# An earlier context load and a GpSimd subtraction in an attention block loop

## The diff under test

SyncE asks, at the head of step b, for block b+3, once the low part of block b+1, which stood in that buffer, is made; block 2 is asked for ahead of the loop. The four subtractions of a step move from VectorE's program to GpSimd's, each behind the same wait for ScalarE's piece. The second path of the kernel (`again`), which this input does not take, gets the same.

```diff
--- before.py
+++ after.py
@@ -377,14 +377,25 @@
                              max_dram.rearrange("(o h t) q -> o h (t q)", o=1, t=QT)).then_inc(max_placed, 16)
                 stack_keys(r, (0, 0), 1)
 
-                def move_block(b, first, last, load):
+                def load_context(b):
+
+                    sp.wait_ge(ctx_lo_done, CT * (r.count(b) - 1))
+                    sp.dma_start(staging[:, b[1]], ctx_rows(b)).then_inc(ctx_loaded[b[1]], 16)
+
+                def move_block(b, load):
                     if load:
-                        sp.wait_ge(ctx_lo_done, CT * (r.count(b) + 1))
-                        sp.dma_start(staging[:, b[1]], ctx_rows(after(b, 2))).then_inc(ctx_loaded[b[1]], 16)
-                    if not last:
-                        for two in range(G // 2):
-                            stack_keys(r, after(b), two)
-                over_blocks(sp, move_block)
+                        load_context(after(b, 3))
+                    for two in range(G // 2):
+                        stack_keys(r, after(b), two)
+
+                load_context((1, 0))
+                move_block((0, 0), True)
+                with sp.Fori(0, LOOPS - 1) as i:
+                    move_block((i, 1), True)
+                    move_block((i + 1, 0), True)
+                move_block((LOOPS - 1, 1), True)
+                move_block((LOOPS, 0), False)
+                move_block((LOOPS, 1), False)
                 sp.wait_ge(ctx_lo_done, CT * (r.past + NB))
                 sp.dma_start(wo_sb, wo_d.rearrange("(c p) n -> p c n", p=P)).then_inc(tail_loaded["wo"], 16)
 
@@ -459,6 +470,16 @@
                     pool.tensor_tensor(c_sb[:, b[1], 1, c], staging[:, b[1], c], c_sb[:, b[1], 0, c].bitcast(F32),
                                        ALU.subtract).then_inc(ctx_lo_done, 1)
 
+            def split_blocks(r):
+
+                def split_block(b, first, last, load):
+                    if load:
+                        for c in range(CT):
+                            pool.wait_ge(ctx_hi_done, CT * (r.count(b) + 2) + c + 1)
+                            pool.tensor_tensor(c_sb[:, b[1], 1, c], staging[:, b[1], c],
+                                               c_sb[:, b[1], 0, c].bitcast(F32), ALU.subtract).then_inc(ctx_lo_done, 1)
+                over_blocks(pool, split_block)
+
             pool.wait_ge(ones_set, 1)
             split(first_run, (0, 0))
             pool.wait_ge(wv_hi_done, 1)
@@ -472,6 +493,7 @@
             pool.memset(acc, 0.0).then_inc(acc_zeroed, 1)
             pool.wait_ge(sampled, G)
             split(first_run, (0, 1))
+            split_blocks(first_run)
 
             with general_path(pool):
                 pool.wait_ge(tail_loaded["wup"], 16)
@@ -491,6 +513,7 @@
                 pool.wait_ge(ones_row_set, 2)
                 split(again, (0, 0))
                 split(again, (0, 1))
+                split_blocks(again)
 
 
             def lo_part(name, lo, w, hi, n=1):
@@ -1135,12 +1158,6 @@
             def attend(r):
                 v.wait_ge(acc_zeroed, r.before + 1)
 
-                def context_lo(b, c):
-
-                    v.wait_ge(ctx_hi_done, CT * (r.count(b) + 2) + c + 1)
-                    v.tensor_tensor(c_sb[:, b[1], 1, c], staging[:, b[1], c], c_sb[:, b[1], 0, c].bitcast(F32),
-                                    ALU.subtract).then_inc(ctx_lo_done, 1)
-
                 def sum_block(b, first, last, load):
                     for s in range(SLOTS):
                         sum_exps(r, b, s, first)
@@ -1148,8 +1165,6 @@
                             value(r, after(b), s // KT, None if first else b, 6)
                         if s % KT == KT - 1 and not last:
                             key_lo(r, after(b), s // KT, 7)
-                        if s % KT == KT - 1 and load:
-                            context_lo(b, s // KT)
                 over_blocks(v, sum_block)
 
             def finish(r):
```

## The computation

```python
def _L0_xattn_ref(q, k, v, w_q, b_q, w_k, b_k, w_v, b_v, w_o, b_o):
    ...
    qh = _split_heads(q @ w_q.T + b_q)
    kh = _split_heads(k @ w_k.T + b_k)
    vh = _split_heads(v @ w_v.T + b_v)
    d_k = qh.shape[-1]
    scores = jnp.einsum('bhqd,bhkd->bhqk', qh, kh) / jnp.sqrt(jnp.float32(d_k))
    attn = jax.nn.softmax(scores, axis=-1)
    out = jnp.einsum('bhqk,bhkd->bhqd', attn, vh)
    ...
    return out @ w_o.T + b_o
...
x = x + _L0_xattn_ref(_layernorm(x, axis=-1), ctx_1024, ctx_1024, ...)
x = x + _L0_attn_ref(_layernorm(x, axis=-1), ...)
x = x + _L0_ffn_ref(_layernorm(x, axis=-1), ...)
```

## The kernel as it stood

| | before |
|---|---|
| median of 3 runs | 2219.5 us |
| the profiled execution: its own time | 2219.89 us |
| its span in the trace | 2218.3 us |
| TensorE (PE) busy | 2070.7 us (93%) |
| VectorE (DVE) busy | 1519.5 us (68%) |
| ScalarE (ACT) busy | 1071.1 us (48%) |
| GpSimd (POOL) busy | 135.7 us (6%) |
| chain that ended last: PE / SyncE's queue / DMA / DVE / ACT | 57% / 16% / 11% / 7% / 6% |
| ScalarE's wait for the context load, L928 | 200.5 us in 46 waits |
| TensorE (matmuls) waiting for ScalarE's exponentials, L594 | 55.2 us in 93 waits |
| context load, issue to landing | 4.8 us |

### Its profile

The page is one execution under the profiler, slowest core; times in us unless marked ns, Lnnn a source line. Parts: engine busy times, 40 slices in busy tenths (PEclk is TensorE's granted clock), DMA queues, the critical chain, the costliest instruction groups (busy, mean ns, idle before and its releaser), DMA issues.

```text
span 2218.3 us, 40235 instructions
## 1 busy us (share of the span) xinstructions
PE 2070.7 (93%) x15011; PEld 1582.7 (71%) x15011; DVE 1519.5 (68%) x1548; ACT 1071.1 (48%) x1266; POOL 135.7 (6%) x47
## 2 busy tenths in 40 slices
PE   6999999999999999999999999999999999993977
PEld 5777777777777777777777777777777777761965
DVE  5666676676666776666767667676766767677766
ACT  2444554555554555555555545555554545552540
POOL 5100000000000000000000000000000000003661
PEclk8999999999999999999999999999999999995978
DMA  5444443444334444344433444334433444354120
GB/s 164 110 105 104 117 102 87 120 104 109 105 96 116 104 107 105 93 120 104 104 104 96 121 104 101 104 97 123 104 96 104 102 123 103 94 164 154 77 76 10
DMA packets 111653, 234.74 MB, mean 106 GB/s; under 512 B 20065, under 2 KB 21761, under 8 KB 104321
## 3 DMA queue, kind: packets, MB, share of 16 engines
q1 hardware_dynamic: 111618, 234.29, 40.2%
HBM read 77.95 MB, written 0.54 MB: 35 GB/s over the span
## 4 chain that ended last, share of the span: by engine, by line
PE 57%; SPq 16%; DMA 11%; DVE 7%; ACT 6%; issue 3%; ACTq 0%; DVEq 0%
PE ps L567 19%; SPq L366 15%; PE ps L564 13%; PE ps L594 11%; DMA staging<-in_ctx 10%; PE ps L606 8%; ACT arena L899 4%; DVE k_split L1101 2%; ACT k_split L906 1%; PE ps L782 1%; PE ps L838 1%; DVE arena_r L1281 1%; PE ps L760 1%; DVE ctx_split L1095 1%; DMA arena<-in_wq 1%
## 5 line engine op out<-in xcount | busy, mean ns | idle before, releaser
L1116 DVE TENSOR_TENSOR arena<-arena 128x1024 f32<-128x1024 f32 x784 | 960.4, 1225 | 349.5 <-ACT arena L899 307.9
L899 ACT ACTIVATE arena<-ps 128x1024 f32<-128x1024 f32 x784 | 757.1, 1024 | 460.3 <-PE ps L594 379.8
L567 PE MATMUL ps<-ctx_split,w_split 128*128 128x512 f32 x2352 | 584.4, 398 | 0.0
L564 PE MATMUL ps<-w_split,ctx_split 128*128 128x512 f32 x2352 | 570.2, 391 | 0.0
L594 PEld LDWEIGHTS ps<-q_stack,k_stack 97*128 97x128 f32 x3136 | 412.1, 190 | 178.6 <-ACT arena L899 86.6
L594 PE MATMUL ps<-q_stack,k_stack 97*128 97x256 f32 x3136 | 476.2, 292 | 56.0 <-ACT arena L899 55.2
L567 PEld LDWEIGHTS ps<-ctx_split,w_split 128*128 128x128 f32 x2352 | 439.5, 193 | 84.8
L564 PEld LDWEIGHTS ps<-w_split,ctx_split 128*128 128x128 f32 x2352 | 428.5, 188 | 81.2
L606 PE MATMUL ps<-arena 128*32 128x256 f32 x6272 | 379.9, 382 | 0.0
L606 PEld LDWEIGHTS ps<-arena 128*32 128x32 f32 x6272 | 183.3, 109 | 169.4 <-issue 67.7
L906 ACT ACTIVATE k_split<-ps,small 128x512 fp32r<-128x512 f32 x196 | 135.0, 689 | 297.9 <-PE ps L567 297.9
(11 more groups left out here) (203 smaller groups left out, 624.5 us busy)
## 6 DMA issues: line engine op xcount, KB each, us to landing
k_stack<-k_split SPq DMA_DIRECT2D x1176, 128.0 KB, 2.4
staging<-in_ctx SPq DMA_DIRECT2D x49, 1024.0 KB, 4.8
wup<-in_wup SPq DMA_DIRECT2D x1, 4096.0 KB, 16.1
wgate<-in_wgate SPq DMA_DIRECT2D x1, 4096.0 KB, 14.2
wdown<-in_wdown SPq DMA_DIRECT2D x1, 4096.0 KB, 24.6
wup<-in_wproj SPq DMA_DIRECT2D x2, 2048.0 KB, 10.3
wgate<-in_wproj SPq DMA_DIRECT2D x1, 2048.0 KB, 8.0
oproj<-in_oproj SPq DMA_DIRECT2D x1, 2048.0 KB, 13.4
```

Of the source, the lines that this page charges most:

```text
L564: mm = pe.matmul(ps[:, bank, :], c_sb[:, b[1], s, c, n * P:(n + 1) * P], w_sb[:, 2 + w, c, :], start=(i == 0), stop=(i == len(terms) - 1))
L567: mm = pe.matmul(ps[:, bank, :], w_sb[:, w, c, n * P:(n + 1) * P], c_sb[:, b[1], s, c, :], start=(i == 0), stop=(i == len(terms) - 1))
L899: act.activation(probs[:, s % 4], ps[:, 2 * (s % 2):2 * (s % 2) + 2, :], ACT.Exp, scale=SCALE).then_inc(exp_done, 1)
L1116: v.tensor_tensor(acc[:, HG * g:HG * (g + 1), :], acc[:, HG * g:HG * (g + 1), :], probs[:, s % 4], ALU.add).then_inc(summed, 1)
```

## Forecast, written ahead of the run

TensorE was taken to bound the block loop nearly everywhere, except where ScalarE waits for the context load. 2219.5 - 90 (that wait) + 4 (lowered clock kept) + 1 (late GpSimd piece) = 2134.5 us, range 2124 to 2160.

## Timing with the edit

The edit saved 4.1% of the run time.

| | before | after |
|---|---|---|
| median | 2219.23 us (2218.13 to 2221.45, 4 runs) | 2129.01 us (2128.8 to 2129.42, 4 runs) |
| ratio, 95% interval | | 0.9592 [0.9576, 0.9609] |
| the profiled execution's span | 2218.3 us | 2127.7 us |
| TensorE busy | 2070.7 us (93%) | 2032.7 us (96%) |
| ScalarE's wait for a loop's context load | 200.5 us in 46 waits | none |

The kernel is 90.2 us faster. First the page of the kernel after: its chain of waits and two of its costly groups (busy us, mean ns, then idle time just before and its releaser).

What follows compares the result with a forecast made beforehand.

Steps and rivals of the forecast that it cites:

- A quiet quarter of a step (from one run of 32 weighted-sum matmuls to the next) takes 9.46 us by TensorE alone, and nothing new will bound it: In the block loop, TensorE limits nearly everywhere; a quarter without a wait takes 9.46 us, four take 37.84 us.
- 1.95 us in each of 46 steps, 90 us, goes: In the loop, loads come 39.79 us apart against 37.84 us for four quiet quarters; the difference, 90 us in all, goes.
- Some stretches at a lowered clock stay, 4 us: In the loop, short stretches at lower granted clock (0.96 in about eight 40 us slices) may partly stay; 4 us kept.
- GpSimd hands the fourth piece over 0.03 us late in each step, 1 us: At each step's head, TensorE waits 0.03 us for GpSimd's last piece of 1.28 us; 47 steps, 1 us added.
- VectorE's relief buys nothing: In the loop, freeing VectorE of four pieces gains no time, since VectorE does not bound a quarter.
- a GpSimd piece grows beside a busy VectorE, and TensorE waits at the head of each step: Pieces take 3.5 us, not 1.28; TensorE waits 2.0 us a step, 94 us, ending about 2228 us; slower overall: 0.03.

## Looking back

### Why the prediction was right, and what it mis-sized

**The main cause.** In the kernel before, ScalarE split a context block as soon as SyncE had issued its load, behind twelve copies. It waited for the load for 200.5 us in 46 steps, and TensorE, which waits for ScalarE's exponentials, stopped. Now the load goes out at the same point of SyncE's order, but for the block after: it is issued 38 us before its first reader (1019.55 against 1057.63), and the wait is none. With the earlier load alone, VectorE still subtracting, the kernel took 2127.43 us; with GpSimd's subtractions alone it took 2218.99 us, no change. The full change took 2129.01 us against 2219.23. So the place of the load in SyncE's order is the whole of the gain.

**"A quiet quarter of a step (from one run of 32 weighted-sum matmuls to the next) takes 9.46 us by TensorE alone, and nothing new will bound it": right.** After the change every quarter takes 9.46 us, and TensorE is busy 40.00 of each 40 us.

**"1.95 us in each of 46 steps, 90 us, goes": right.** It was worked out from the distance between loads. Its two parts are now measured apart. ScalarE can be 2.66 us late before TensorE loses time: two quarters of before lost 2.10 and 1.26 us for waits of 4.73 and 3.93 us, and with the load issued only three copies earlier a wait of 3.70 us cost 1.07 us; the 38 steps of before without a lowered clock all give 2.64 to 2.67 us. The mean wait of before, 200.5 / 46 = 4.36 us, therefore cost 1.70 us, 78 us in all. The rest was clock. In eight steps TensorE ran slow right behind such a pause. One of them, in the kernel before (the pause and the matmuls behind it, then a stretch with its granted clock third from the end):

```profile
994.72 0.73 PE L594 MATMUL ps<-q_stack,k_stack 97*128 97x256 f32 x4 [1.30 <-ACT arena L899]
...
996.22 4.50 PE L567 MATMUL ps<-ctx_split,w_split 128*128 128x512 f32 x12
```

```profile
996.80:1000.10 3.30, 3.30 (x10) 2.56 (x9) 3.20 (x4) 0.64 (x1) 0.00 (x0) 0.50 0.00 0
```

In seven of the eight, twelve matmuls took about 4.50 us like these instead of 2.91, 1.6 us more; behind the first pause the slow stretch was spread over two groups and cost 1.2 us. That is 12 us. The two parts make 90 us, and 90.2 were measured.

**"Some stretches at a lowered clock stay, 4 us": wrong, the step that was mis-sized.** None stayed in the loop. They came only with the pauses. In the kernel before and in the one with GpSimd's part alone, TensorE paused before the scores for 1.1 to 1.4 us (2.1 the first time) in every other step and for 0.6 to 1.0 us in the steps between. Each of the eight groups of slow matmuls of either kernel stood behind one of the 23 longer pauses, and the other 15 had none behind them. With the fourth piece made twice, pauses of 0.99 and 1.07 us at the steps' heads brought none, and those of the kernel with the load three copies earlier none either. Its longest was 1.16 us, while a pause of 1.14 us with GpSimd's part alone had a slow group behind it. The Trainium skill ("TensorE: Matmul & The Clock Gate", Part 1) says that the clock is either full or half and follows how busy TensorE has been; the trace agrees so far as those groups go, with a granted clock of 0.50 there and a 128x512 matmul of up to 632 ns instead of about 390. What makes one pause bring a lowered clock and the next not isn't settled here.

**"GpSimd hands the fourth piece over 0.03 us late in each step, 1 us": wrong by that 1 us.** The piece took 1.28 us, as forecast, and was ready 0.13 us ahead in each of the 47 steps. This term and the one before it are 5 of the 5.5 us by which the forecast, 2134.5 us, was too high.

**"VectorE's relief buys nothing": right.** The four pieces of each step cost VectorE 128.6 us in all before, and the kernel without them is no faster, with the late load (2218.99) or with the early one (2129.01 against 2127.43 with VectorE's pieces kept).

**The rival, "a GpSimd piece grows beside a busy VectorE, and TensorE waits at the head of each step": the price was right, the condition did not come.** When GpSimd made the fourth piece twice, 1.36 us more, TensorE lost 1.27 us a step and the kernel took 2188.81 us. But in the changed kernel the 188 pieces of the loop take 1.28 us on average, as those ahead of the loop did, and no GpSimd piece of any run took over 1.30 us; 3.5 us, the case that the prediction priced, came nowhere.

### What to carry to other kernels

A load that its reader wants at once costs its queue place and its landing, however short the DMA's share of the span is; ask for it one step earlier, if the buffer is free by then, before moving work between engines. A wait on an engine that feeds the bound one is free up to that engine's slack, here 2.66 of 4.36 us, so price the waits above the slack and not their sum. Moving work off an engine that bounds nothing left the time here as it was, and left the engine that took it no more than 0.1 us of slack.

### What the runs showed of the hardware

In these kernels a load landed later when copies were issued right behind it. In the kernel before, the 1 MB loads of the loop landed in 4.7 to 5.1 us (median 4.8) with no copy behind them. With the load issued three copies earlier, and so with three stack copies of 128 KB right behind it on the same queue, 46 loads took 6.0 to 7.1 us (median 6.5), and the copies took 6.2 us instead of 2.4. Copies stood ahead of the load in both. The 1.9 us of earlier issue were mostly lost that way. Whether the copies' own traffic or their place in the queue does it was not tried apart.

VectorE's sum of exponentials, 1024 elements in each partition with both inputs in SBUF, grew where it started while GpSimd was subtracting. With GpSimd's part alone, after a late load, the two meet. The line of the sums in that kernel, and in the full change (ns min/median/max):

```profile
L1128 DVE TENSOR_TENSOR arena<-arena x704: 1214/1225/1486, 100.1 to 1849.6; 128x1024 f32<-128x1024 f32 x176
```

```profile
L1139 DVE TENSOR_TENSOR arena<-arena x741: 1224/1226/1227, 99.3 to 1849.4; 128x1024 f32<-128x1024 f32 x186
```

With GpSimd's part alone, 46 sums began 0.40 us before a GpSimd piece ended (as at 1035.89 us) and took up to 1486 ns instead of 1226. With the fourth piece made twice, the overlap was 0.17 to 0.19 us in 46 sums and 0.32 us in one, and they grew by 0.03 to 0.04 and 0.17 us. In all 93 the growth is the overlap less 0.14 to 0.15 us, so by these runs a sum waits for the rest of GpSimd's piece but for that first part. GpSimd's pieces did not grow (1.26 to 1.27 us beside these sums), and where a piece began in the last 0.15 us of a sum, 38 times, the sum did not either. In the full change GpSimd's pieces fall beside VectorE's reads of PSUM, and no sum is longer than 1227 ns; in the kernel before, with the same late load and VectorE subtracting, the longest took 1228 ns. The Trainium skill ("GPSIMD Engine Reference", 1. Specifications) names contention of GpSimd with VectorE instructions that have two SBUF inputs; these rows agree.
